# A four-stage transformer chain on one core: head of the projection block, second attention, stage openings, and identity transposes on a waiting TensorE

**Profiler page.** One profiled execution on the slowest core, in us unless ns is written; L12 is line 12 of the kernel. 1 busy time (PEld: TensorE's weight loads), 2 busy tenths in 40 slices (PEclk: granted clock), 3 DMA queues, 4 the chain that ended last, 5 costly groups with the idle time before them and its releaser, 6 DMA issues. The chain is left out here.

```text
span 4275.9 us, 79780 instructions
## 1 busy us (share of the span) xinstructions
PE 3985.2 (93%) x25128; PEld 2997.4 (70%) x25192; DVE 2597.1 (61%) x5330; ACT 2088.8 (49%) x3818; POOL 1671.6 (39%) x1521
## 2 busy tenths in 40 slices
PE   5998899999999969999999699899999969999999
PEld 3777566666666648888888577555555558888887
DVE  8995788888888844333332333588888753333332
ACT  4332788887888832111111222588888831111121
POOL 2110889788888722222221000355555501111111
PEclk7999999999999989999999899999999989999999
DMA  6877999999999940010000477532333230000000
GB/s 224 288 275 266 373 332 332 334 334 321 337 330 328 318 145 30 30 33 31 30 30 10 172 278 283 180 136 112 117 131 112 96 136 30 30 30 30 30 30 20
DMA packets 388048, 714.69 MB, mean 167 GB/s; under 512 B 32068, under 2 KB 184644, under 8 KB 387672
## 3 DMA queue, kind: packets, MB, share of 16 engines
q1 hardware_dynamic: 385896, 708.32, 46.6%
q10 hardware_dynamic: 1776, 1.84, 0.1%
HBM read 517.07 MB, written 192.98 MB: 166 GB/s over the span
## 5 line engine op out<-in xcount | busy, mean ns | idle before, releaser
L2228 DVE TENSOR_TENSOR ff_act_l<-ff_act_full,ff_act_h 128x512 fp32r<-128x512 f32 x256 | 220.0, 859 | 992.7 <-POOL ff_act_h L2196 992.7
L551 POOL TENSOR_TENSOR bias<-bias,mask 128x1024 f32<-128x1024 f32 x384 | 813.5, 2158 | 6.8 <-DMA bias<-bias 4.6
L2163 ACT ACTIVATE ff_act_full<-psum,ff_b 128x512 f32<-128x512 f32 x256 | 176.6, 690 | 1243.5 <-PE psum L92 1243.5
L444 DVE CUSTOM_DVE_ANT_0 shifted<-psum,bias 128x1024 f32<-128x1024 f32 x512 | 620.6, 1212 | 61.8 <-PE psum L376 49.1
L2196 POOL TENSOR_SCALAR ff_act_h<-ff_act_full 128x512 fp32r<-128x512 f32 x256 | 162.9, 636 | 1237.9 <-ACT ff_act_full L2163 1237.9
L498 ACT ACTIVATE weights<-shifted,least 128x1024 f32<-128x1024 f32 x512 | 589.9, 1152 | 91.1 <-DVE least L444 82.0
L386 PE MATMUL psum<-ident,weights 128*128 128x128 f32 x4096 | 557.2, 279 | 8.8 <-issue 4.9
L386 PEld LDWEIGHTS psum<-ident,weights 128*128 128x128 f32 x4096 | 445.2, 141 | 163.1 <-issue 136.8
L1015 POOL TENSOR_SCALAR normal<-weights,inverse 128x896 f32<-128x896 f32 (+7 forms) x512 | 381.9, 749 | 317.7 <-DVE inverse L936 229.2
L961 ACT ACTIVATE weights<-shifted,least 128x896 f32<-128x896 f32 (+7 forms) x512 | 396.5, 775 | 80.3 <-DVE least L917 66.5
L917 DVE CUSTOM_DVE_ANT_0 shifted<-psum,ahead 128x896 f32<-128x896 f32 (+7 forms) x512 | 381.8, 746 | 58.3 <-PE psum L836 40.8
(11 more groups left out here) (226 smaller groups left out, 7046.8 us busy)
## 6 DMA issues: line engine op xcount, KB each, us to landing
bias<-bias SPq DMA_DIRECT2D x512, 512.0 KB, 5.7
k_stack<-k_stack_rows SPq DMA_DIRECT2D x128, 512.0 KB, 6.8
q_stack_rows<-out_h SPq DMA_DIRECT2D x128, 256.0 KB, 2.4
q_stack_rows<-out_l SPq DMA_DIRECT2D x128, 256.0 KB, 2.5
k_stack_rows<-out_h SPq DMA_DIRECT2D x128, 256.0 KB, 2.7
k_stack_rows<-out_l SPq DMA_DIRECT2D x128, 256.0 KB, 2.8
q_pair<-q_stack_rows SPq DMA_DIRECT2D x64, 512.0 KB, 6.2
q_stack<-q_stack_rows SPq DMA_DIRECT2D x64, 512.0 KB, 6.5
```

Source lines behind the costliest of these rows:

```text
L444: dve.tensor_tensor_reduce(out=shifted[:, u % 2, :], in0=psum[:, bank:bank + 2, :].rearrange("p b n -> p (b n)"), in1=bias[:, u % RING, :] ...
L551: pool.tensor_tensor(bias[:, u % RING, :], bias[:, u % RING, :], mask[:, tile, :], ALU.add).then_inc(summed, 1)
```

**Timings so far.**

| | before |
|---|---|
| median of three runs | 4280.22 us (4279.99 to 4281.3) |
| the profiled execution | 4277.65 us |
| its span in the profile | 4275.9 us |
| TensorE busy | 3985.2 us, 93% of the span |
| VectorE, ScalarE, GpSimd busy | 2597.1, 2088.8, 1671.6 us |
| mean granted TensorE clock | 0.974 of full speed |

**Task.**

```python
x = adapter(x, domain_id); x = rotate(x, theta, phi)   # x is [4, 1024, 512]: the front of the kernel
# layer L2: adaptive norm, 16 heads of 32, additive bias [4, 16, 1024, 1024] and mask, then an MLP
x = _ln(src) * (1.0 + scale) + shift
scores = where(mask, -inf, (q / sqrt(32)) @ k.T + attention_bias)
x = x + (softmax(scores) @ v) @ Wo + bo
x = x + _gelu2((_ln(x) * g2 + beta2) @ W1 + b1) @ W2 + b2     # D = 512, F = 2048
# layer L3: plain norm, causal attention, gated MLP
h = layernorm(x, gamma1, beta1)
Q, K, V = h @ Wq + bq, h @ Wk + bk, h @ Wv + bv               # the projection block
attn = softmax(where(causal, Q @ K.T / sqrt(32), -inf))
x1 = x + (attn @ V) @ Wo + bo
x2 = x1 + gelu(layernorm(x1, gamma2, beta2) @ W1 + b1) @ W2 + b2
return x + g * (x2 - x)
```

**Patch.** A new `project_head` keeps q and k weights, the first rows and the first transposed tile of project in memory that is laid out together with the first feed-forward; the last tile of that feed-forward loads, splits, normalises and transposes them, and project opens with the split of the v weights alone. In project's later tiles the four transposes each stand ahead of one of the products 8 to 11. In the causal attention the weights are transposed as they are, eight buffers deep. The inverses of a phase's 16 units are made by one instruction, widened by GpSimd, transposed by TensorE (two transposes for each pair), copied by ScalarE, and multiplied into the weighted sum by VectorE; GpSimd adds the bias of v. The values have two buffers, and the weighing goes in 5 pieces of two key tiles. In the feed-forward openings VectorE splits W1's first piece after the normalisation, and W2's after the first tile. A scale goes into the rounding of a weight. The first mask load of the biased attention is issued at the end of the front. At waits of the front's and the feed-forwards' openings TensorE transposes the identity 10 to 60 times into a PSUM bank that is idle then. The diff, cut to its core:

```diff
+def keep_busy(pe, out, ident, count):
+
+    for _ in range(count):
+        pe.transpose(out, ident, ident)
...
+    def high_part(self, act, g, i):
+        if i == 0:
+            act.wait_ge(self.loaded[g], DMA * (self.loads_before[g] + len(self.groups[g])))
+        _, high, _, raw, scale = self.groups[g][i]
+        act.activation(high, raw, ACT.Copy, scale=scale).then_inc(self.rounded, 1)
+
+    def low_part(self, dve, g, i):
+        _, high, low, raw, scale = self.groups[g][i]
+        dve.wait_ge(self.rounded, self.until(g) - len(self.groups[g]) + i + 1)
+        if scale == 1.0:
+            dve.tensor_tensor(low, raw, high.bitcast(F32), ALU.subtract).then_inc(self.split, 1)
+        else:
+            dve.scalar_tensor_tensor(out=low, in0=raw, scalar=scale, in1=high.bitcast(F32), op0=ALU.mult,
+                                     op1=ALU.subtract).then_inc(self.split, 1)
...
+            with ExitStack() as both:
+                head = self.project_head(both)
+                with ExitStack() as memory:
+                    self.feed_forward(memory, 0, head)
+                with ExitStack() as memory:
+                    self.project(memory, head)
...
+        SCORE, BIAS, EXP = 6, 5, 4
+        WEIGHTS, SHIFTED = 8, 4
+        PIECES = (3, 5, 7, 9, 11)
...
                 def transpose(it, u, number):
-                    pe.wait_ge(normed, number + 1)
+                    pe.wait_ge(exped, number + 1)
...
+                    count = len(parts) // len(PIECES)
+                    for which, k in parts[count * piece:count * (piece + 1)]:
+                        last = k == tiles(which) - 1
+
+                        at = P if last else 0
                         for j in range(HG):
-                            mm = pe.matmul(psum[DH * j:DH * (j + 1), WEIGHT[number % 2], at:256],
-                                           values[:, k, DH * j:DH * (j + 1)],
-                                           turned[:, phase % 2, j, base(pair) + k, at:256],
-                                           start=k == 0, stop=k == tiles(pair) - 1,
-                                           tile_position=(0, DH * j))
-                        if k == tiles(pair) - 1:
-                            mm.then_inc(weighted, 1)
+                            pe.matmul(psum[DH * j:DH * (j + 1), WEIGHT[which], at:256],
+                                      values[:, g % 2, k, DH * j:DH * (j + 1)],
+                                      turned[:, phase, j, base(phase, which) + k, at:256],
+                                      start=k == 0, stop=last, tile_position=(0, DH * j))
+                    for which, k in parts[count * piece:count * (piece + 1)]:
+                        if k != tiles(which) - 1:
+                            continue
+                        pe.wait_ge(widened, 2 * it + phase + 1)
+                        for half in range(2):
+                            at = 8 * which + 4 * half
+                            mm = pe.transpose(psum[:, WEIGHT[which], 256 + P * half:256 + P * (half + 1)],
+                                              inverse_wide[:, phase, at:at + HG, :].rearrange("p h d -> p (h d)"),
+                                              ident[:, :])
+                        mm.then_inc(weighted, 1)
...
+                def invert(it, phase):
+                    number = 2 * it + phase
+                    dve.wait_ge(exped, NU * (number + 1))
+                    need(dve, widened, number - 1)
+                    dve.reciprocal(inverse[:, phase, :], total[:, phase, :]).then_inc(inverted, 1)
+
+                def take(it, phase):
+                    number = 2 * it + phase
+                    dve.wait_ge(inverse_out, number + 1)
+                    need(dve, result_out, number - 1)
+                    dve.tensor_tensor(scaled[:, phase, :, :], psum[:, WEIGHT[0]:WEIGHT[1] + 1, 0:256],
+                                      inverse_rows[:, phase, :, :], ALU.mult).then_inc(taken, 1)
...
-                    need(act, normed, number + 1 - SLOTS)
-                    act.activation(weights[:, u % SLOTS, 0:n], shifted[:, u % SLOTS, 0:n], ACT.Exp,
+                    before, u2, _ = ahead_of(it, u, 1 - WEIGHTS)
...
+                def take_inverse(it, phase):
+                    number = 2 * it + phase
+                    act.wait_ge(weighted, 2 * (number + 1))
+                    need(act, taken, number - 1)
+                    act.activation(inverse_rows[:, phase, :, :], psum[:, WEIGHT[0]:WEIGHT[1] + 1, 256:512], ACT.Copy
+                                   ).then_inc(inverse_out, 1)
...
-                def normalise(it, u, number):
-                    n = keys(u) * P
...
+                def widen(it, phase):
+                    number = 2 * it + phase
                     pool.wait_ge(inverted, number + 1)
-
-                    _, u0, _ = ahead_of(0, u, -SLOTS)
-                    before = transposes_before(it + (u - SLOTS) // U, u0) + halves(u0)
-                    need(pool, transposed, before)
+                    need(pool, weighted, 2 * (number - 1))
                     apart(pool)
-                    pool.tensor_scalar(normal[:, u % SLOTS, 0:n], weights[:, u % SLOTS, 0:n], inverse[:, u % 8:u % 8 + 1],
-                                       1.0, ALU.mult, ALU.mult).then_inc(normed, 1)
-
-                def make_mask(b, tile):
-                    if tile == 0:
-                        pool.wait_ge(mask_in, DMA * (b + 1))
+                    pool.tensor_copy(inverse_wide[:, phase, :, :],
+                                     inverse[:, phase, :].unsqueeze(2).broadcast_to([P, 16, DH])).then_inc(widened, 1)
...
+                def finish(it, phase):
+                    number = 2 * it + phase
+                    if isinstance(it, int) and it == 0 and phase == 0:
+                        pool.wait_ge(constants_in, constants_all)
+                    pool.wait_ge(taken, number + 1)
+                    need(pool, stored[phase], 2 * DMA * it)
                     apart(pool)
-                    pool.tensor_scalar(mask[:, tile, :], mask_u8[:, tile, :], MASKED, 1.0, ALU.mult,
-                                       ALU.mult).then_inc(mask_made, 1)
+                    pool.tensor_tensor(result[:, phase, :, :].rearrange("p w q -> p (w q)"),
+                                       scaled[:, phase, :, :].rearrange("p w q -> p (w q)"),
+                                       v_bias[:, bass.ds(it, 1)].broadcast_to([P, 512]), ALU.add).then_inc(result_out, 1)
...
+                    sp.dma_start(self.mask_u8[:, :, :].bitcast(I32), ins["mask"][0].rearrange("(t p) k -> p t k", p=P)
+                                 ).then_inc(self.mask_in, DMA)
...
+                    if isinstance(n, int) and n < 2:
+                        keep_busy(pe, psum[:, 7, 0:P], ident[:, :], 14 if n == 0 else 60)
                     pe.wait_ge(hidden_low, n + 1)
...
+                        if isinstance(n, int) and n < 2:
+                            keep_busy(pe, psum[:, 7, 0:P], ident[:, :], 22)
                         pe.wait_ge(mixed_low, n + 1)
...
+                    if isinstance(n, int) and n == 0:
+                        keep_busy(pe, psum[:, 7, 0:P], ident[:, :], 50)
                     pe.wait_ge(rows_ready, TT * (n + 1))
...
+                pe.wait_ge(x_high, 1)
+                keep_busy(pe, psum[:, 7, 0:P], ident[:, :], 10)
...
+        def start(ff_weights):
+            chunks = lambda name: ins[name].rearrange("(c p) n -> p c n", p=P)
+            head.weights = Weights(self, [[
+                (chunks(name)[:, c:c + 1, :], *(part[:, c:c + 1, :] for part in w), scale) for c in range(DC)]
+                for name, w, scale in (("L3_Wq", head.wq, 1 / math.sqrt(DH)), ("L3_Wk", head.wk, 1.0))])
+            head.constants_in, head.constants_all = self.constants_by(4)
+
+        def sp(sp, f, free, stored, wo_free):
+            if f != 1:
+                return
+            sp.wait_ge(*free)
+            head.weights.load(sp, 0)
+            sp.wait_ge(*stored)
+            sp.dma_start(rows[:, 0, :, :], self.rows[1][0:TB, :].rearrange("(t p) d -> p t d", p=P)
+                         ).then_inc(head.rows_in[0], DMA)
+            sp.wait_ge(*wo_free)
+            head.weights.load(sp, 1)
+            for dst, src in ((gamma[:, :], ins["L3_gamma1"]), (beta[:, :], ins["L3_beta1"]),
+                             (head.qk_bias[:, 0:DC], ins["L3_bq"]), (head.qk_bias[:, DC:2 * DC], ins["L3_bk"])):
+                sp.dma_start(dst, src).then_inc(head.constants_in, DMA)
+
+        def pe(pe, c, banks):
+            if c == 0:
+                pe.wait_ge(head.normed, TT)
+            need(pe, head.affine_made, c - 1)
+            for t in range(TT):
+                mm = pe.transpose(psum[:, banks[c % 2], P * t:P * (t + 1)], rows[:, 0, t, P * c:P * (c + 1)], ident[:, :])
+            mm.then_inc(head.turned, 1)
...
+        def pool(pool, f, free):
+            if f == FC - 1:
...
```

(136 more changed lines are left out.)

455 lines of the change are left out of this document (214 added, 241 removed).

**Forecast.** TensorE, busy 93% of the span, was taken to bound the kernel almost everywhere, with idle time at seams and part of the causal attention to win. 28 + 13 + 30 + 16 + 10 = 97 us, so 4183 us, between 4145 and 4225.

**Outcome.** The kernel now needs 0.96% less time.

| | after |
|---|---|
| median of four runs | 4241.31 us (4237.31 to 4242.96); before beside it 4280.76 |
| ratio to before | 0.9904, 95% interval 0.9887 to 0.9921 |
| the profiled execution | 4242.96 us |
| its span in the profile | 4241.0 us |
| TensorE busy | 4025.7 us, 95% of the span |

The kernel is faster by about 40 us, where 97 were forecast; the time lies above the forecast's range. These are lines of the page of the kernel after: busy time of each engine with its share and its number of instructions, and three of the rows in 40 slices (now of 106 us each).

A forecast was written before the change was run, and what follows sets the result against it.

The forecast's parts named there:

- the openings: Two feed-forward openings, 55 and 53 us: warm products and transposes, and moved W1 and W2 splits, give 8 us each, 16 in all.
- the front with the mask: Front of the kernel and mask load: the front's warm products give about 5 us, the early mask 5.
- project's opening: Start of project: its head work moves under the feed-forward's last tile; 30 us idle and 4 slow products, less 6: 28 us.
- the seven waits on the split tile: Project's other waits, 17.2 us together: covered by the product now following the last transpose, 13 us more.
- I count 30 us: Causal attention, 697 us: GpSimd's normalisation leaves the chain, VectorE sheds 78.5 us of reciprocals, 128 transposes add about 16; gain 30.
- The strongest way to the other side: Attention paced by ScalarE's exponentials, stalled by bunched weighing; slow identities outlast waits; ends at 4300 us; slower by over 0.2%: 0.03.

**Why the time fell by 40 us and not by 97.**

Between the same marks of the two traces, project gave 49 us where 41 were forecast, the causal attention 1 where 30 were, the openings 6 where 16 were, and the front with the mask less than 1 where 10 were; the rest of the two feed-forwards took 22 us back, for which the forecast had no term.

**The main cause of the gain is project's opening.** The forecast took 28 us from it (30 us of waiting and 4 us of slow products, less 6 us for the seam that takes their place) and 13 us from the seven waits on the split tile behind it. The seam from the feed-forward's last product to project's first went from 33.9 to 5.7 us, which is 28.2. Here is what is left of it after, TensorE's timeline:

```profile
2377.06 1.97 PE L1794 MATMUL psum<-ident,ff_project_rows 128*128 128x128 f32 x8 [2.76 <-DVE ff_project_rows L1842]
...
2391.47 0.77 PE L90 MATMUL psum<-ff_project_xt_h,project_wq_h 128*128 128x512 f32 x1 [5.65 <-PEq L2050]
```

The transposes of the first rows now stand inside the feed-forward and wait 2.76 us instead of 17.88; the wait of 5.65 us is the change of stage. Behind it project itself got 20.6 us shorter: its waits for a split tile fell from 17.2 us in seven to 3.0 us in two, and its clock is 0.99 where the stretch before had 0.97. Some 3 us of the 20.6 came with the new layout: half of project's products are 0.227 to 0.229 us apart in mean, where all were 0.233 before. In return the end of the feed-forward grew by some 6 us, since the head's transposes wait there and the products right after them run at the low clock (0.83 granted over 2376 to 2392 us). Net, project gave some 43 us for the 41 forecast. This step was right in its mechanism; that the size fits as well is in part luck, since the 3 us from the layout were not in the forecast.

**The main cause of the shortfall is the causal attention's jump back.** The forecast counted 30 us for a shorter chain of work per unit. The chain did get shorter: an iteration of 32 units without a jump takes 40.9 us where it took 42.4, and 16 of them make 24 us; some 4 more came at the opening. TensorE's work in the stage fell by 11 us, from 635 to 623, although 128 transposes came in that the forecast priced at 16 us, and its idle time before the transposes, with the jumps' waits taken off, from 52.0 to 29.5 us. But the stage as a whole gained 1.1 us. At each of its five jumps back TensorE stood twice, for 6.9 us together in mean, for nothing that the profile shows, while packets of instructions arrived. A jump made an iteration 1.5 to 3 us longer before and 7 to 9 us longer after, and the five took back nearly all of the gain: 28.8 us. In the stage 63 packets of 16 KB moved on the queue that brings TensorE's instructions, where 18 had before. Moving the loop by 40 TensorE instructions, with nothing in it changed, brought 19 packets, jumps of 1.4 to 3 us, and 4217.4 us; moving the loop of the kernel before by 72 instructions brought its jumps the same loss, and 4302.42 us. So where the loop lies in the program decides whether it is kept between rounds, and it was worth 24 us to the kernel after and 20 us to the one before. The step that failed is "I count 30 us": it priced work and waits and took the loop's jump for given. With the loop moved the attention takes 682.3 us between the marks where it took 710.5 before: it gives 28 of the 30 us that were forecast, and 4217 us lies in the forecast's range (4145 to 4225).

What in the placement decides is not settled. A round has 1,593 instructions in the kernel before and 1,624 after. By the addresses in the compiled programs, at 64 bytes an instruction, the loop begins some 165 instructions into a block of 16 KB in the kernel before and touches seven blocks; 72 instructions later it touches eight. In the kernel after it begins within the first few instructions of a block and would touch seven, as it does 40 instructions later. Were all four loops to begin 5 to 38 instructions earlier than these addresses say, the two that are fetched again would touch eight blocks and the two that are kept seven. That seven are kept and eight are not is thus argued, and was not tested by itself.

The Trainium skill, "Runtime: NRT & Kernel Launch", section "Instruction fetch mechanics", says that instructions are refilled in blocks of 16 KiB, that TensorE's instruction memory holds 2,048 instructions, and that a taken branch to a target outside of the current two-page window waits for a fetch. The trace agrees on the blocks (63 packets for 1.03 MB) and on the wait (3.58 and 2.99 us at one jump). By that window a loop of about 1,600 instructions would be fetched in every round; here the runs differ, since the loop of the kernel before went five rounds without one packet on TensorE's queue.

**The first feed-forward lost 20 us that the forecast didn't have.** Some 6 are those of project's first transposes, above. The other 14 or so are eight tiles of 102.5 us, from one tile's first product to the next's, where they took 100.6. TensorE's products on the normalised tile are 0.2333 us apart where they were 0.2269, those on the activations 0.2290 in mean where they were 0.2270, and those that read Wo (the attention's output weights, also laid out anew) 0.2334 where they were 0.2267. With 1,536, 1,536 and 336 such products this makes 10, 3 and 2 us. After, at a border of the first two kinds:

```profile
2370.43 0.39 PE L92 MATMUL psum<-ff_w_h,ff_act_l 128*128 128x512 f32 x1
2370.66 0.39 PE L90 MATMUL psum<-ff_w_h,ff_act_h 128*128 128x512 f32 x1
2370.88 0.39 PE L91 MATMUL psum<-ff_w_l,ff_act_h 128*128 128x512 f32 x1
2371.11 0.39 PE L92 MATMUL psum<-ff_w_h,ff_act_l 128*128 128x512 f32 x1
2371.34 0.40 PE L90 MATMUL psum<-ff_project_xt_h,ff_w_h 128*128 128x512 f32 x1
...
2373.91 0.40 PE L92 MATMUL psum<-ff_project_xt_h,ff_w_l 128*128 128x512 f32 x1
```

The last two are eleven products apart, 2.57 us. The second feed-forward, whose tensors lie where they lay before, kept 0.2270 us for the products on its normalised tile, so that the place of the tensors is the likely cause. Which of them does it is not shown: with 32 bytes of padding that moved the feed-forward's weights, but not the tile that it now shares with project, the spacing stayed at 0.2333 us and the kernel took 4236.5 us; the same padding brought project's products of q and k with its second tile, which it moved, from 0.2333 to 0.2290 us in mean. The step that failed is that the forecast had no term for the feed-forward under which project's opening was moved: it took that work to be free there, and the shared layout to cost nothing.

**The openings gave 6 of the 16 us.** The first feed-forward's fell by 7.8 us, as forecast (8). The second's grew by 1.8. TensorE's timeline of the latter (L98 are the transposes of the identity):

```profile
3390.59 8.19 PE L98 MATMUL psum<-ident 128*128 128x128 f32 x60 [5.40 <-PEq L716]
3402.83 0.47 PE L90 MATMUL psum<-ff_wo_h,ff_ctx_h 128*128 128x512 f32 x1 [4.04 <-DVE ff_ctx_l L2328]
...
3431.92 4.01 PE L2178 MATMUL psum<-ident,ff_normal 128*128 128x128 f32 x16 [3.56 <-DVE ff_normal L2341]
```

Its granted clock is up as well, from 0.68 to 0.81, but this opening hangs on the attention's last store. That now comes after a copy, a multiplication and an addition on three engines (0.60, 0.69 and 1.04 us) behind TensorE's last product, and issues 3.0 us after it. The sixty identities end 4.04 us before the context's products can start, and the second batch of thirty ends 3.56 us before the transposes, which take 4.01 us as before, at a granted clock of 0.50. The first feed-forward's transposes, with a wait of 1.18 us in front, took 1.09 us for eight at 1.00. The step that failed took warm products to shorten an opening whose first data come later.

**The front and the mask gave nearly none of the 10 us.** In the front the products behind the identities still start 2.2 us later (83.51 against 81.31 us for the projection's first); behind sixty identities TensorE waited 7.15 us for VectorE's split. The mask's wait of 15.4 us at the biased attention's opening is gone, but the load of the first k was then waited for, 9.56 us, so that the first score comes 2.3 us earlier than before, and the biased attention takes 1.7 us longer. The step that failed took the wait for the mask, which ended last, for the only one.

**The strongest way to the other side** was that bunched weighing stalls ScalarE and that identities outlast their waits, ending at 4300 us. Neither showed: ScalarE's exponentials have 86.1 us of idle time in the stage, 70.0 of it for VectorE's minimum, and in the two feed-forward openings five of six stretches of identities ended 1 to 4 us before what TensorE then waited for, and the sixth ended with it. That the attention's gain would be eaten was right, by another cause.

**What to carry to other kernels.**

When an edit changes the number of instructions ahead of a hot loop or in it, the loop's jumps have to be looked at by themselves: the loop's engine idle on "issue" at every jump, and packets on its instruction queue in every round, say that the loop is being fetched again, and a few dozen idle instructions ahead of it may give the time back. Price a stage by its period without the jump and with it, not by the mean. Work hidden under another stage costs no time in itself, but the tensors that move with it change the layout that the stage above them reads, so measure the host stage's own product spacing too.

**What the runs showed of the hardware.**

- A loop of about 1,600 TensorE instructions ran five rounds with no packet on TensorE's instruction queue (2888.8 to 3337.1 us of the kernel before). Placed 72 instructions later it drew 62 packets in the stage for 18, and the changed kernel's loop drew nine in every round until it was moved by 40. The loss in the changed kernel is some 5.4 us a jump (five iterations with a jump take 243.0 us, and 216.2 with the loop moved), in two stops of TensorE.
- The same fp32r product of 128x512 ran at 0.2267 or 0.2333 us apart at a full granted clock, by which tensors it reads, in one and the same stage. Moving one operand, project's second transposed tile, by 32 bytes brought its products of q and k from 0.2333 to 0.2290 us.
- Identities ahead of a wait did not always leave the clock up behind it: after 3.56 us of waiting sixteen transposes took 4.01 us (0.25 us each, granted clock 0.50, the lower level of 1.2 GHz), after 1.18 us of waiting eight took 1.09 us (0.14 us each, granted clock 1.00, the upper level of 2.4 GHz).
